# A row tile of 384 and one of 128 keys share a slot: the short one first

### What is the reference?

```python
x = x + _L0_cond_ref(x, cond_64, ...)               # mixture of experts
xn = layernorm(x, g_in)
q = (xn @ Wq).reshape(b, n, H, DH).transpose(0, 2, 1, 3) * scale
k, v = split(xn @ Wkv)                              # null key and value are put in front
sim = jnp.einsum('bhid,bjd->bhij', q, k) + bias
sim = jnp.where(causal_mask, neg, sim)
sim = jnp.where(mask_p[:, None, None, :], sim, neg)
attn = jax.nn.softmax(sim, axis=-1)
out = jnp.einsum('bhij,bjd->bhid', attn, v)
out = layernorm(out @ Wo, g_out)
x = x + out
```

### What does the change do?

In slots 1 and 4 of every step the tile of 128 keys comes first in the list and lies in columns 0 to 127 of the bank; the tile of 384 keys comes second, in columns 128 to 511. TensorE, VectorE and ScalarE all follow the list.

```diff
-    UNITS = [[(0, 3, 0)], [(0, 2, 0), (0, 0, 3 * P)], [(0, 1, 0), (1, 1, 2 * P)],
-             [(1, 3, 0)], [(1, 2, 0), (1, 0, 3 * P)]]
+    UNITS = [[(0, 3, 0)], [(0, 0, 0), (0, 2, P)], [(0, 1, 0), (1, 1, 2 * P)],
+             [(1, 3, 0)], [(1, 0, 0), (1, 2, P)]]
```

### Where does the old version spend its time?

How to read it: one execution, slowest core, us unless ns; L and a number is a source line. 1 busy time by engine, 2 the same in 40 slices (tenths; PEclk the granted TensorE clock), 3 DMA queues, 4 the chain that set the end, 5 groups by cost and what they waited for, 6 DMA issues and landing times.

```text
span 195.9 us, 4167 instructions
## 1 busy us (share of the span) xinstructions
PE 185.1 (95%) x1261; PEld 145.2 (74%) x1262; DVE 165.4 (84%) x494; ACT 136.5 (70%) x377; POOL 66.0 (34%) x162
## 2 busy tenths in 40 slices
PE   7999999899799999999999999999999999998970
PEld 2687789768669696877869696877769695967750
DVE  6678788888998798989888897989798797988685
ACT  2734430358998787979787897979697886978440
POOL 7261934200460334126122603522160306021243
PEclk9999999999999999999999999999999999999996
DMA  4949900000010461083129205511910371010003
GB/s 133 234 107 296 323 14 0 3 0 2 0 59 3 118 211 57 3 227 119 37 56 270 60 3 140 186 57 30 272 65 22 100 228 54 8 54 3 0 0 107
DMA packets 20243, 17.94 MB, mean 92 GB/s; under 512 B 5877, under 2 KB 16254, under 8 KB 20222
## 3 DMA queue, kind: packets, MB, share of 16 engines
q1 hardware_dynamic: 19422, 17.29, 29.8%
q10 hardware_dynamic: 800, 0.39, 0.7%
HBM read 16.93 MB, written 0.75 MB: 90 GB/s over the span
## 4 chain that ended last, share of the span: by engine, by line
PE 84%; DVE 10%; issue 3%; ACT 2%; POOL 0%; DVEq 0%; ACTq 0%
PE bank L926 64%; PE bank L1109 17%; DVE hidden L720 1%; DVE xn L867 1%; ACT hidden L578 1%; DVE neg_s L817 1%; ACT q_both L546 1%; PE bank L1026 1%; PE bank L1050 1%; DVE stats L731 1%; DVE stats L855 1%; DVE x_sb L879 0%; PE bank L946 0%; PE bank L1174 0%; DVE hidden L665 0%
## 5 line engine op out<-in xcount | busy, mean ns | idle before, releaser
L578 ACT ACTIVATE hidden<-neg_s,neg_max 128x512 f32<-128x512 f32 (+3 forms) x128 | 71.0, 555 | 17.0 <-DVE neg_max L817 15.2
L817 DVE CUSTOM_DVE_ANT_0 neg_s<-bank,bias_sb,neg_null_now 128x512 f32<-128x512 f32 (+3 forms) x128 | 65.6, 545 | 13.0 <-PE bank L926 12.5
L1109 PE MATMUL bank<-ident,hidden 128*128 128x128 f32 x320 | 48.5, 275 | 0.1
L926 PE MATMUL bank<-k_hi,q_both 128*128 128x512 f32 (+3 forms) x128 | 45.4, 360 | 2.4 <-DVE q_both L750 1.1
L1109 PEld LDWEIGHTS bank<-ident,hidden 128*128 128x128 f32 x320 | 36.5, 141 | 2.6 <-issue 0.4
L926 PE MATMUL bank<-probsT,v_sb 128*64 128x256 f32 (+3 forms) x264 | 38.0, 430 | 0.0
L926 PE MATMUL bank<-k_lo,q_one 65*128 65x512 f32 (+3 forms) x128 | 37.5, 323 | 0.0
L926 PEld LDWEIGHTS bank<-k_hi,q_both 128*128 128x128 f32 x128 | 24.2, 189 | 10.5 <-issue 5.9
L265 ACT ACTIVATE probsT<-bank 128x512 f32<-128x512 f32 x40 | 23.6, 590 | 9.2 <-PE bank L1109 8.9
L926 PEld LDWEIGHTS bank<-probsT,v_sb 128*64 128x64 f32 x264 | 16.4, 136 | 17.2 <-issue 15.4
L267 DVE COPY probsT<-bank 128x512 f32<-128x512 f32 x40 | 27.4, 686 | 1.4 <-PE bank L1109 0.6
(11 more groups left out here) (150 smaller groups left out, 228.9 us busy)
## 6 DMA issues: line engine op xcount, KB each, us to landing
bias_sb<-fside_16xSxS_dram SPq DMA_DIRECT2D x8, 512.0 KB, 5.3
inv_wide<-inv_dram SPq DMA_DIRECT2D x28, 128.0 KB, 2.9
bias_sb<-fside_16xSxS_dram SPq DMA_DIRECT2D x8, 384.0 KB, 4.5
bias_sb<-fside_16xSxS_dram SPq DMA_DIRECT2D x8, 256.0 KB, 3.9
bias_sb<-fside_16xSxS_dram SPq DMA_DIRECT2D x8, 128.0 KB, 3.0
wq_sb<-L_cond_Wq_dram SPq DMA_DIRECT2D x1, 512.0 KB, 4.4
wo_sb<-L_cond_Wo_dram SPq DMA_DIRECT2D x1, 512.0 KB, 8.8
out_dram<-x_sb SPq DMA_DIRECT2D x3, 128.0 KB, 1.8
```

The lines of the kernel that those rows point to most:

```text
L578: nc.scalar.activation(probs[:, b, h, at_t[t]:at_t[t] + w], neg_s[:, (b + i) % 2, off:off + w], ACT.Exp, bias=neg_max[:, b, h * QT + t:h * ...
L817: nc.vector.tensor_tensor_reduce(out=neg_s[:, (b + i) % 2, off:off + w], in0=S_BANK[(b + i) % 2][:, off:off + w], in1=bias_sb[:, par, h, a ...
L926: return nc.tensor.matmul(o, a, b, start=start, stop=stop, skip_group_check=loose)
L1109: last = nc.tensor.transpose(T_BANK[(b + i) % 2][:, cols(c)], probs[:, b, h, at:at + P], ident[:])
```

### How fast was the old version?

| | before |
|---|---|
| median of 3 runs | 197.82 us (197.67 to 198.59) |
| profiled execution | 197.78 us, its span 195.9 us |
| TensorE busy | 185.1 us (95% of the span) |
| VectorE busy | 165.4 us (84%) |
| ScalarE busy | 136.5 us (70%) |
| GpSimd busy | 66.0 us (34%) |

### What happened to the run time?

The kernel needs nearly the same time, 0.37% more.

The changed kernel takes 198.72 us (median of 11 runs, 198.19 to 199.32) where the kernel before takes 197.88 us in the same comparison (11 runs, 197.51 to 198.92). The ratio is 1.0037, with a 95% interval of 1.0021 to 1.0052: slower by about 0.7 us by the ratio, which is taken over all runs, and by 0.84 us between the medians. The profiled execution took 198.41 us, with a span of 196.5 us against 195.9 us before.

A forecast was written before the change was run, and what follows sets the result against it. TensorE, busy for 95% of the span, was taken to bound the kernel, its matmul group unchanged. 197.8 us minus at most 0.1 us from the earlier exponentials behind the last slot gave about 197.7 us, between 197.1 and 198.4 us.

The forecast's parts named there:

- the hand-over from VectorE to ScalarE: Slots with a 384 and a 128 tile: ScalarE begins about 0.28 us earlier, ends the slot 0.05 to 0.1 us earlier.
- the group: The four score matmuls of a slot with a 384 and a 128 tile on TensorE, expected to stay at 0.53 us.
- The way to the other side: TensorE's new order hides a weight load worse: a tenth more per 0.53 us group, 32 slots, 1.7 us; slower, chance 0.07.
- The forecast's own sum: ScalarE's slot, counted from VectorE's start: 0.34 + 0.66 us, then 0.62 us of long exponential, gives 1.62 us; 1.66 before.
- the small gain: Behind the last slot, where nothing else fills TensorE, earlier exponentials can reach the end: 0.1 us at most.

### Why was the prediction wrong?

The forecast was 197.7 us, between 197.1 and 198.4 us, because nothing on TensorE should change and the hand-over from VectorE to ScalarE should save 0.1 us at most. The kernel became slower, 198.72 us, ratio 1.0037 (1.0021 to 1.0052). That is within the 0.5% that was given a chance of 0.86, but clear of 1 on the side that was not forecast.

**The main cause is the order of TensorE's own matmuls.** In each of the two slots of a step that hold a 384 and a 128 tile, TensorE makes two wide score matmuls (384 columns) and two short ones (128 columns), each with a weight load of its own, and then four transposes of 128 columns. The kernel before makes the wide ones first; the changed kernel makes them last, right ahead of the transposes. From a slot's first score matmul to the next slot's first it then takes 1.015 us instead of 0.990. The chain that ended last is TensorE's there but for 2.8 us near 175 us, so 25 ns in each of the 29 such slots between 53 and 181 us make 0.73 us, or 0.70 without the one that lies in these 2.8 us. Less 0.1 us gained in the attention's first step (below) that is about 0.6 us, inside the 0.42 to 1.03 us that the ratio's interval allows. With TensorE's order alone put back, and VectorE, ScalarE and the layout left as changed, a slot takes 0.990 us and the kernel 197.96 us, against 197.94 us before. With TensorE's order alone changed, a slot takes 1.015 us and the kernel 198.44 us.

**The step that failed:** "all matmuls in place, with the same widths and the same weight loads; only the pairs trade places. So I expect the group to stay at 0.53 us." The changed kernel's chain has 0.57 to 0.58 us for the group, and 0.44 instead of 0.46 us for the transposes behind it. The same instructions in another order did not take the same time. Load by load, these are the mean times in ns from one weight load's start to the next over 14 slots; the loads S1 to S4 are the score matmuls', T1 to T4 the transposes', and N is the next slot's first:

| order on TensorE | S1-S2 | S2-S3 | S3-S4 | S4-T1 | T1-T2 | T2-T3 | T3-T4 | T4-N | sum |
|---|---|---|---|---|---|---|---|---|---|
| wide, wide, short, short (before) | 109 | 179 | 176 | 136 | 60 | 111 | 109 | 109 | 989 |
| short, short, wide, wide (changed) | 110 | 113 | 112 | 176 | 176 | 112 | 108 | 108 | 1015 |
| short, wide, wide, short | 109 | 112 | 177 | 177 | 61 | 109 | 109 | 109 | 963 |
| wide, short, short, wide | 110 | 179 | 108 | 137 | 152 | 112 | 108 | 108 | 1014 |

Loads follow each other mostly 0.11 us apart, and 0.18 us apart where wide matmuls hold them back. Both the kernel before and the changed one have two loads held back so. With the wide matmuls last it is the transposes' loads that are held back, and they take 0.54 instead of 0.42 us from the start of the first to the end of the last. What the changed kernel lacks is the load that comes only 60 ns behind the one ahead: that saves the order of before some 50 ns, of which it loses 26 on the load just ahead (136 ns). The rest is the 25 ns.

The Trainium skill, "TensorE: Matmul & The Clock Gate", section "LDWEIGHTS (loading the stationary operand)", gives a load time of columns / 1.2 ns; for 128 columns that is an estimate of 107 ns, whatever the number of rows. The traces agree for most loads: they start 0.11 us apart, those of 65 rows as those of 128, though one in the order of before comes after 0.06 us and the single records last 0.14 to 0.19 us. The same page of the Trainium skill, section "Back-to-back issue gap", has the spacing of matmuls set by both operations, load and matmul, and gives 81 ns for 128 columns; here the four transposes take 0.44 us, 0.11 us each, so the measurement decides.

**The way to the other side was the right one, its size was not.** The forecast's strongest way to a slower end, in a side that had a chance of 0.07, was that the new order could hide a weight load less well, 0.05 us for each of 32 slots, 199.5 us. The group of four did grow by 0.04 to 0.05 us, but some 0.02 us comes back in the transposes behind it. That price was drawn round the group and not up to the next slot, and so came out at more than twice the loss.

**The hand-over to ScalarE went as forecast.** ScalarE was to begin 0.28 us earlier and to end a slot 0.05 to 0.1 us earlier; in one slot it began 0.26 us and ended 0.11 us earlier (0.24 and 0.11 us in the mean of 29 slots), and its idle time before the next slot went from 0.83 to 0.97 us. (The forecast's own sum, 1.62 us against 1.66, gave 0.04 us and not 0.05 to 0.1.) Its waits for VectorE's maxima fell from 15.2 to 11.1 us in all. Almost none of it moves the end while TensorE is busy: with the short tile first everywhere but on TensorE the kernel took 197.96 us, against 197.94 us before.

**Where the small gain came was misjudged.** It was placed behind the last slot. From the first transposes behind the last 16 value matmuls to the end of the span it is 12.7 us in both kernels (195.9 - 183.22 and 196.5 - 183.85): nothing came. It came at the start of the attention, where the chain of the kernel before passes through ScalarE's exponentials (start, us, what):

```profile
49.52 0.83 ACT hidden L578 x2
50.38 0.59 DVE neg_s L817
51.01 1.10 ACT hidden L578 x4
52.16 0.66 PE bank L1109 x4
```

In the changed kernel it passes through VectorE and TensorE there:

```profile
49.55 0.70 DVE q_both L750
50.32 0.72 PE bank L926 x2
51.03 0.44 PE bank L1109 x4
```

From the long piece of TensorE ahead of it (44.12 and 44.05 us) to the first value matmuls (56.34 and 56.17 us) it took 12.22 us before and 12.12 us after. The kernel with the short tile first everywhere but on TensorE took 12.09 us there, the three with TensorE's order alone changed 12.20 to 12.24 us, so the tenth of a us belongs to the hand-over. That it has about the size forecast is luck, for it was forecast at another place; and it is a fraction of TensorE's 0.73 us.

**What stays open.** The runs show that the order counts, and by how much, not why the engine handles a load so. The four totals can be booked as two costs of 25 ns each: a wide matmul last ahead of the transposes, and two short ones side by side. Short, wide, wide, short has neither (0.964 us); wide, wide, short, short and short, short, wide, wide have one and two (0.990 and 1.015 us); wide, short, short, wide has both (1.014 us). But that fits three numbers to four, and the single loads do not show two separate costs: a load 136 or 137 ns behind the one ahead stands in two of the three orders with short ones side by side, and not in short, short, wide, wide. What makes a load come after 60 ns is not shown. Which of a pair, its high or its low part, stands last was not varied by itself. In the times alone the three kernels with TensorE's order changed from before have intervals that reach 1.000 or nearly so (1.0015, 0.9978 and 1.0022); it is the traces that tell them apart.

### What carries over to other kernels?

Where TensorE bounds a kernel with short matmuls that each load new weights, the order of wide and short ones can be a cost of its own, as the 25 ns a slot were here: count from the first matmul of a group to the first of the next, weight loads included, not the group alone. A list that sets the order for several engines should be split before it is changed: the order that suits VectorE and ScalarE need not be the one that suits TensorE. Here a smoother hand-over on engines with time to spare was paid for on the one that had none.

### What did the runs show of the hardware that was not expected?

The four loads of the transposes pass in 0.42 us behind a short matmul (128 columns) and in 0.51 to 0.54 us behind a wide one (384 columns). Single loads of 128 columns start 0.06 to 0.18 us apart, by what runs around them. Four matmuls and four transposes of the same widths take from 0.964 to 1.015 us by order alone, a span of 5%.

A step's 16 value matmuls and the two score matmuls behind them, 2.96 us in most steps, now and then take longer: 3.44 us once in the trace before, 3.45 and 3.13 us in that after, 3.70 us once with the order short, wide, wide, short; the other three traces have none. The chain calls the gap "issue" and names no wait, but the rows of GpSimd tell one. A step's first score matmuls wait until GpSimd has cast `q_one`; in these four cases it had first to prepare a bias whose DMA came late. In the trace before:

```profile
162.20 1.48 POOL L386 TENSOR_SCALAR_AFFINE_SELECT bias_sb<-bias_sb 128x256 f32<-128x256 f32 x4 [3.74 <-DMA bias_sb<-fside_16xSxS_dram]
...
163.63 1.34 POOL L469 CAST q_one<-q_both 64x512 fp32r<-64x512 f32 x2
...
165.08 0.47 PE L926 MATMUL bank<-k_hi,q_both 128*128 128x512 f32 x1 [0.42 <-issue]
```

The cast ends at 164.97 us and the score matmul starts at 165.08. In the other three cases it starts 0.10 us behind the end of the cast as well (94.34 and 94.44, 130.04 and 130.14 in the trace after, 129.90 and 130.00 with the order short, wide, wide, short).

One such gap is over half as large as the whole effect studied here, so a single pair of executions could not have told it; it took the length of the slots.
